# First attention: the copy of the weighted values moved in front of the projections, half of the projection evictions moved to VectorE

## What was changed

ScalarE copies the weighted values in unit 3 of a slot, ahead of the projections, where it did so in unit 0 of the next slot, behind them. For all but the first batches VectorE evicts the two entangled projections (`take_entangled`, in its own unit 3, between the decay product and the maximum); ScalarE evicts the other two, and waits until VectorE has evicted its pair.

```diff
-            def take_projection(L, b, decayed):
+            def take_projection(L, b, decayed, alone=True):
                 act.wait_ge(L.proj_done, b.n + 1)
+                if not alone:
+                    act.wait_ge(L.ent_ev, b.n * 2 + 2)
...
-                if decayed:
+                if decayed and alone:
                     act.activation(pf[:, 0, 1, :], bank[6][:, 128:256], ACT.Identity, bias=bias_q[:, 2:3],
                                    scale=SCALE * ENT).then_inc(L.ent_ev, 1)
...
             def unit1(bb, g):                      # ScalarE
                 b = bb.back(1)
-                if g == 0 and bb.back(3).live:
-                    take_pv(L1, bb.back(3))
                 if g == 3 and bb.back(3).live:
                     take_out(L1, bb.back(3))
                 for lag, stage in ((1, exponent), (2, take_turned)):
                     ub, ug = unit_back(b, g, lag)
                     if ub.live:
                         stage(L1, ub, ug)
+                if g == 3 and bb.back(2).live:
+                    take_pv(L1, bb.back(2))
...
                 if g == 3 and bb.back(-3).live:
-                    take_projection(L1, bb.back(-3), True)
+                    take_projection(L1, bb.back(-3), True, isinstance(bb.n, int) and bb.n == 0)
...
+            def take_entangled(b):                 # VectorE
+                dve.wait_ge(L1.proj_done, b.n + 1)
+                dve.wait_ge(L1.rest, b.n)
+                dve.tensor_scalar(pf[:, 0, 1, :], bank[6][:, 128:256], SCALE * ENT, bias_q[:, 2:3], ALU.mult, ALU.add
+                                  ).then_inc(L1.ent_ev, 1)
+                dve.tensor_scalar(pf[:, 1, 1, :], bank[6][:, 384:512], bias_t[:, 3:4], None, ALU.add
+                                  ).then_inc(L1.ent_ev, 1)
...
             def unit1(p, par, g):                  # VectorE, behind pick(nb, ng)
+                if g == 3 and bb.back(-3).live:
+                    take_entangled(bb.back(-3))
                 if b.live:
                     maximum(b, g)
```

## What the kernel has to compute

```
q, k   = heads(x @ Wq.T + bq),   heads(x @ Wk.T + bk)
eq, ek = heads(x @ Weq.T + beq), heads(x @ Wek.T + bek)
scores = q @ k.T * SCALE + ENT * (eq @ ek.T) * SCALE * decay
ctx    = softmax(scores) @ mixed_values        # the weighted values
x      = layernorm(x + layernorm(x + ctx @ Wo.T + bo) * g + b)
```

## Baseline

| | before |
|---|---|
| median of 3 runs | 388.97 us (387.16 to 389.45) |
| the profiled execution's own time / its span | 389.25 us / 387.5 us |
| busy: TensorE / VectorE / ScalarE / GpSimd | 335.4 / 249.0 / 221.8 / 217.3 us |
| busy from 60 to 160 us of the span, same order | 94.70 / 79.71 / 87.08 / 81.01 of 100 us |
| granted TensorE clock, mean | 0.967 |

### Profiler output for the unedited kernel

How to read it: one execution, slowest core, us unless ns; L and a number is a source line. 1 busy time by engine, 2 the same in 40 slices (tenths; PEclk the granted TensorE clock), 3 DMA queues, 4 the chain that set the end, 5 groups by cost and what they waited for, 6 DMA issues and landing times. The chain is left out here.

```text
span 387.5 us, 10827 instructions
## 1 busy us (share of the span) xinstructions
PE 335.4 (87%) x3540; PEld 259.0 (67%) x3540; DVE 249.0 (64%) x797; ACT 221.8 (57%) x511; POOL 217.3 (56%) x405
## 2 busy tenths in 40 slices
PE   2785899999899999985788989899797999999992
PEld 1764678877778777874577777777553765666661
DVE  5643877877878778856456766776953159544444
ACT  1366388799999897685576666664452332222220
POOL 8668344788888887886743333321014354654551
PEclk9899599999999999999899999999998999999997
DMA  6857545444455453223242433430016320443311
GB/s 125 224 151 205 136 144 166 143 152 134 122 157 151 145 160 125 63 77 110 63 124 71 115 84 105 114 94 20 3 55 192 115 81 3 120 133 115 128 29 27
DMA packets 51003, 43.42 MB, mean 112 GB/s; under 512 B 20816, under 2 KB 42144, under 8 KB 50960
## 3 DMA queue, kind: packets, MB, share of 16 engines
q1 hardware_dynamic: 49920, 42.29, 37.3%
q0 software_dynamic: 512, 0.48, 0.9%
q10 hardware_dynamic: 528, 0.10, 0.1%
HBM read 32.24 MB, written 10.62 MB: 111 GB/s over the span
## 5 line engine op out<-in xcount | busy, mean ns | idle before, releaser
L641 POOL TENSOR_TENSOR stk<-stk 128x512 f32<-128x512 f32 x32 | 40.7, 1275 | 40.0 <-ACT stk L1319 36.6
L1448 DVE TENSOR_REDUCE top<-bank 128x4 bf16<-128x512 f32 x64 | 44.2, 690 | 26.9 <-PE bank L731 24.9
L1133 ACT ACTIVATE prob_t<-bank 128x512 f32<-128x512 f32 x64 | 38.1, 597 | 33.8 <-PE bank L747 32.9
L1430 DVE TENSOR_TENSOR bank<-bank,decay 128x512 f32<-128x512 f32 x64 | 44.4, 695 | 14.1 <-issue 13.8
L1685 DVE TENSOR_TENSOR stk<-bank,stk 128x512 f32<-128x512 f32 x32 | 22.1, 691 | 45.4 <-POOL stk L641 44.3
L1440 DVE TENSOR_REDUCE shift<-bank 128x4 bf16<-128x512 f32 x64 | 43.9, 685 | 11.2 <-issue 10.9
L1319 ACT ACTIVATE stk<-bank 128x512 f32<-128x512 f32 x32 | 19.0, 597 | 54.4 <-PE bank L1029 54.3
L476 POOL TENSOR_TENSOR rest<-pf,parts 128x512 f32<-128x512 f32 (+1 forms) x32 | 29.2, 913 | 36.0 <-ACT parts L1112 35.7
L1123 ACT ACTIVATE prob<-bank 128x512 f32<-128x512 f32 x64 | 39.3, 614 | 17.5 <-PE bank L710 16.9
L769 PE MATMUL bank<-prob_t,vmix 128*32 128x128 f32 x1024 | 42.7, 279 | 5.9 <-ACT pvs L1150 5.9
L482 POOL TENSOR_TENSOR parts<-rest,parts 128x512 bf16<-128x512 f32 (+1 forms) x32 | 29.2, 913 | 31.8 <-ACT parts L1116 31.8
(11 more groups left out here) (195 smaller groups left out, 766.6 us busy)
## 6 DMA issues: line engine op xcount, KB each, us to landing
stk<-parts_dram SPq DMA_DIRECT2D x48, 192.0 KB
stk<-shares_dram SPq DMA_DIRECT2D x64, 128.0 KB, 2.9
parts_dram<-parts SPq DMA_DIRECT2D x16, 384.0 KB, 2.8
stk<-parts_dram SPq DMA_DIRECT2D x48, 128.0 KB
stk<-parts_dram SPq DMA_DIRECT2D x48, 64.0 KB
parts_dram<-parts SPq DMA_DIRECT2D x16, 192.0 KB, 2.3
w<-in_L_ffn_w_dram SPq DMA_DIRECT2D x3, 512.0 KB, 6.5
x_tok<-in_x_dram SPq DMA_DIRECT2D x4, 256.0 KB, 6.1
```

What stands on the lines that cost most here:

```text
L641: pool.tensor_tensor(h1[kk % 2], sg[kk % 2], share[kk], ALU.mult).then_inc(weighted, 1)
L1133: act.activation(prob_t[g][:].rearrange("p h t -> p (h t)"), bank[2 + g % 2][:], ACT.Exp).then_inc(L2.exped, 1)
L1430: dve.tensor_tensor(at, at, decay[:].unsqueeze(1).broadcast_to([128, GH, S]), ALU.mult).then_inc(L1.picked, 1)
L1448: dve.tensor_reduce(top[:, b.par, GH * g:GH * g + GH], bank[0][:].rearrange("p (h t) -> p h t", h=GH), AX.X, ALU.max).then_inc(L2.maxed, 1)
```

## Forecast, written ahead of the run

TensorE was taken to set the pace in the first attention. From 388.97 us the prediction took off the 5.9 us wait and added 1 us for GpSimd's lag, giving 384.0 us, range 381.8 to 387.6 us.

## Measured

Faster: a run takes 1.1% less time than it did.

The kernel took 385.16 us (median of 5 runs, 382.96 to 385.84) against 388.97 us before (median of 5, 387.16 to 390.13). The ratio is 0.9891, with a 95% interval of 0.9856 to 0.9926: 1.1% faster.

A forecast was written before the change was run, and what follows sets the result against it.

The forecast's parts named there:

- What bounds it: First attention: TensorE sets the pace, losing about 0.46 us per 8.15 us slot before weighing the values, 5.9 us in all.
- How the wait goes: ScalarE's copy, put ahead of four projections, ends about 1 us earlier; the weighing product stops waiting, gaining the whole 5.9 us.
- the term that was named as the whole gain: ScalarE's copy of the weighted values put first, ending about 1 us earlier: 5.9 us over the span.
- the one without a price: Two evictions leaving ScalarE free it of 0.5 us per slot, letting the exponents keep up with TensorE; no gain counted.
- VectorE: Two gained evictions near 0.28 us each move its maximum by 0.1 to 0.3 us; idle time absorbs this, nothing counted.
- ScalarE's new wait for VectorE: Before ScalarE's projections: the wait should have ended before ScalarE reaches them; no cost counted.
- GpSimd: In its loop of four slots it needs the full 8.15 us, against TensorE's 7.69 us; its lag takes back 1 us.
- The feared way to 390 us: Saturated GpSimd in its loop and VectorE's later maxima stretch slots beyond the removed wait, ending near 390 us; no separate chance.

## Afterwards

### Why the prediction was right, and where a step of it failed

**The main cause.** The slot of the first attention became shorter since ScalarE evicts two projections less in it, and not since the copy of the weighted values stands first. With VectorE's evictions alone, and the copy left behind the projections, the kernel took 0.9899 of the time before; with the whole change it took 0.9891. With the copy put first alone, and four evictions on ScalarE, the slot stayed at 8.1 us, where the other two had slots of 7.5 to 8.0 us. That kernel took 0.9944 of the time before (0.9917 to 0.9972), a gain of about 2 us; its trace shows 0.26 us in eight slots and 0.4 us from the second slot ahead of them to the end. What gives the rest is open; added to the evictions on VectorE, the order made no difference that the times can tell. Each eviction comes 0.25 us behind the one before it, so two of them are the 0.5 us by which the slot shrank, from 8.13 to 8.16 us to about 7.6 us; in the last two of eight slots it was 7.83 and 7.99 us, as GpSimd lagged.

**What bounds it: right.** The prediction said that TensorE sets the pace and loses about 0.46 us in each slot on one wait, 5.9 us over the span. After the change that wait is 0.0 us. With GpSimd's loop written out too, TensorE is busy 89.50 of the 90 us from 60 to 150 us, where it was 85.13 us before, and the kernel took 0.983 of the time before, which is 6.6 us less. So the 5.9 us were near the right size: without its waits TensorE itself sets the slot. The 6.6 us also hold what the written-out loop would give the kernel before by itself, which was not tried; the handover is 0.47 us shorter than it was there.

**How the wait goes: wrong.** The prediction said that the copy, put first, ends about 1 us earlier, that the product then does not wait, and that this is the whole 5.9 us. It gave the two evictions less a second part, to free 0.5 us of ScalarE so that the exponents keep up, and it put no price on that part. With the copy put first alone the product did stop waiting, and TensorE waited 0.35 us before the next turn of the probabilities, since that needs ScalarE's exponent and turned copy, which stood behind the same four evictions as before. Eight slots became 0.26 us shorter out of 65.22 us: the term that was named as the whole gain was worth next to nothing in the slot, and the one without a price was worth the 0.5 us. The step took the wait for a matter of one instruction, and it was one of everything that ScalarE does in order between two of TensorE's needs. In the profile before, this could be seen: the turned copy of that unit ended at 131.85 us, and TensorE's next turn began at 132.07 us, 0.22 us later.

```profile
131.20 0.65 ACT L1141 COPY prob_t<-bank 128x512 f32<-128x512 f32 x1
...
132.07 0.60 PE L720 MATMUL bank<-ident,prob 128*128 128x128 f32 x4
```

With the copy put first alone the turn began 0.14 us behind that copy, so of the 0.46 us only 0.08 us could be had while the evictions stood ahead of it.

**VectorE: right.** The two evictions were sized at 0.28 us each and took 0.34 us, at a distance of 0.26 us. The maximum came 1.12 us after the start of the decay product ahead of it (112.61 to 113.73 us), against 0.93 us before (127.10 to 128.03 us), a shift of 0.19 us inside the 0.1 to 0.3 us forecast. TensorE's weight load waited 0.7 us in all for that maximum, three times from 60 to 150 us; with GpSimd's loop written out no such wait is listed, though VectorE evicted the same. ScalarE's new wait for VectorE does not appear among the waits from 60 to 150 us.

**GpSimd: right in kind, too small in size.** The prediction took 1 us off for GpSimd's lag in its loop of four slots, without working it out; its own figures, four slots of 8.15 us against TensorE's 7.69 us, make 1.84 us. Written out, the loop's slots fell from between 7.9 and 8.6 us to 7.6 us, and the kernel went from 0.9891 to 0.9830 of the time before, 0.61% or 2.4 us. The traces show two parts: 0.55 us in the slots, and 1.52 us in the handover, where ScalarE waits for the last spill of the first attention to land (2.3 us with the loop, 1.1 us without). The prediction spoke of the lag in the loop and not of what the late spill costs behind it. The measured 385.16 us lies 1.2 us above the 384.0 us that it named: the lag cost 1.4 us more than it took off, and the gain was 0.7 us more than its 5.9 us. A gain of 1.1%, with an interval of 0.7 to 1.4%, leaves open whether it is over 1%, which was held the likelier. The feared way to 390 us, slots stretched by GpSimd and VectorE beyond the wait, did not come: the longest of eight slots was 7.99 us.

**Right for the wrong reason.** The sum came out near by luck in one step: the wait was priced rightly, but given to the order of the copy, and the change happened to hold the two evictions too. Both halves take ScalarE's work from ahead of one of TensorE's needs, the copy; only the evictions take 0.5 us from ahead of the turned copy as well. A change that had only put the copy first would have been forecast at the same 5.9 us, and its traced slots gained 0.26 us.

The Trainium skill, Perfetto Trace Analysis, under Optimization Strategy, advises to find the gaps on the engine that one optimizes, what ends them, and to make those dependencies start sooner or complete faster. The runs agree with a reserve: the dependency started 1 us sooner with the copy put first, and the gap came back 0.35 us wide at the next instruction that needed the same engine.

### What to carry to other kernels

Where an engine that should be saturated waits for an in-order engine, list all that it needs from that engine until the next unit, and ask what is still late once the first wait is gone: taking work off the engine that is waited for moves all that stands behind it forward, reordering moves only what is put first. Two evictions of 0.25 us, moved to an engine with idle time, made the slot 0.5 us shorter; 1 us of head start for one copy made it 0.03 us shorter. Ask also which engine has the next shorter slot, in its loop and outside it, and follow its lag to the end of the stage: here 1.52 of the 2.07 us that it cost in the traces were paid at the handover.

### What the runs showed of the hardware beyond what was expected

- GpSimd's instructions took the same time in its loop and written out (1.16 us for the remainder, 0.46 us for a sum of 128x128), but a slot of them took 7.9 to 8.6 us in the loop and 7.6 us written out. The difference lies between instructions: in the loop the sum waited 0.21 to 0.26 us behind the product that it needs, and written out it began 0.07 to 0.08 us behind it. What in the loop makes these gaps is not shown.
- ScalarE's evictions of 128x128 from PSUM last 0.40 us in the profile but start 0.25 to 0.27 us apart, and VectorE's last 0.34 us and start 0.26 us apart. What an eviction costs a busy engine is the distance. The Trainium skill, Perfetto Trace Analysis, under Optimizing Scalar/DVE Operations, gives each engine an access overhead per instruction as busy time, and says that the profiled latency is about twice that, since the half in which the write is acknowledged overlaps with the next instruction. The trace agrees that part of the duration overlaps: 0.14 us of 0.40 us on ScalarE.
- An open point: a second place in PSUM for the weighted values, so that TensorE need not wait for the copy at all, was not tried: the first attention uses all eight banks, and in a shared bank two engines could write and read at once. The Trainium skill, PSUM — Partial Sum Buffer, under PSUM bank collisions raise a hardware error, states that the hardware does not arbitrate such accesses; no run here shows it.
